# V through a DRAM scratch, long VectorE work moved, and a rebuilt head in a small ViT block

### What does this kernel compute?

```python
h = concat([cls, patches @ W.T + b], 1) + pos                 # 592 x 256
x = layernorm(h)                                              # eps 1e-5
q, k, v = (x @ W_n.T + b_n for n in "QKV")                    # 16 heads of 64
a = softmax(where(tril, q @ k.T / 8, -1e5))                   # 37 x 37 per image and head
h = h + sum_over_heads((a @ v) @ W_O) + b_O
quantize = lambda W: clip(round(W / (mean(abs(W)) + 1e-5)), -1, 1)
h = h + relu(layernorm(h) @ quantize(W1).T + b1) @ quantize(W2).T + b2   # hidden 1024
```

### What does the change do?

V tiles are stored to a DRAM tensor and read back by pairs of images (eight transfers of 36 keys and two of the last keys). Chunk 0 of the input comes in two transfers, the weights at its front; the constants come in one transfer behind the chunks and are added through a one-hot matrix with more rows; there are six warm-up matmuls for eight. Tile 0 is normalised by VectorE straight from PSUM, and its transposes stand ahead of tile 4's last embedding passes. The low part of V's weights moves from VectorE to GpSimd. The sums of magnitudes move behind the low parts of all tiles, the total's matmul behind projection 0, and the quantization is cut into quarters that are spread over the pairs. The output weights get storage of their own, and the transposes in the FFN move by one or two steps.

```diff
-KEYS = 32
...
+KEYS = SEQ - 1
+def emptied(at):
+    return {1: 3, 2: 2}.get(at, at + 1)
+LAST_TILE = [(2 * SEQ * (p + 1) - 1) // 128 for p in range(PAIRS)]
...
+FIRST = SEQ + 2
...
+PIECE = DIM + 256
...
-WARM = 8
...
+WARM = 6
...
+TILE_AFTER = {1: 2, 4: 3, 5: 4}
+COPY_AFTER = {1: 2, 3: 3, 4: 4}
...
+        v_rows = nc.dram_tensor("v_rows", (TOKENS, FF), F32, kind="Internal").ap()
...
+            sp.dma_start(xw_sb[:, 0, 0:PIECE], xw[0][:, 0:PIECE]).then_inc(ld_xw[KP], 16)
+            sp.dma_start(xw_sb[:, 0, PIECE:], xw[0][:, PIECE:]).then_inc(ld_xw[0], 16)
+            for k in range(1, KP):
                 sp.dma_start(xw_sb[:, k, :], xw[k]).then_inc(ld_xw[k], 16)
-                if k == 2:
-                    sp.dma_start(pos_sb[0:KEYS, :], pos[0:KEYS, :]).then_inc(ld_small, 16)
-                    sp.dma_start(pos_sb[KEYS:SEQ, :], pos[KEYS:SEQ, :]).then_inc(ld_small, 16)
-                    sp.dma_start(first_sb[0:1, :], cls).then_inc(ld_small, 16)
-                    sp.dma_start(first_sb[1:SEQ, :], tok_bias.broadcast_to([SEQ - 1, DIM])).then_inc(ld_small, 16)
+            sp.dma_start(first_sb[:, :], first_rows).then_inc(ld_small, 16)
...
+            def values_stored(i):
+                t, n = TILES[i]
+                sp.wait_ge(v_ready, emptied(2 * i + 1))
+                sp.dma_start(v_rows[t:t + n, :], Vt[0:n, i, :]).then_inc(v_stored[i], 16)
+            def values_of_pair(p):
+                at, b = 64 * (p % 2), p // 2 * 2
+                for i in range(LAST_TILE[p] + 1):
+                    sp.wait_ge(v_stored[i], 16)
+                sp.dma_start(Vc[at:at + KEYS, b:b + 2, :],
+                             v_rows[2 * SEQ * p:2 * SEQ * (p + 1), :].rearrange("(e s) n -> s e n", e=2)[0:KEYS]
+                             ).then_inc(vc_ready, 16)
+            def last_keys(side):
+                at = 64 * side + KEYS
+                sp.dma_start(Vc[at:at + 1, :, :].rearrange("p (g e) n -> p g e n", e=2),
+                             v_rows.rearrange("(g q e s) n -> q s g e n", g=4, q=2, e=2)[side][KEYS:SEQ]
+                             ).then_inc(vc_ready, 16)
+            values_stored(0)
+            p = 0
             for i in range(NT):
-                for n, copy in enumerate(value_copies(i)):
-                    if i < NT - 1 or n % 2 == 0:
-                        laid_out(sp, i, *copy)
+                if i < NT - 1:
+                    values_stored(i + 1)
+                while p < PAIRS and LAST_TILE[p] <= i:
+                    values_of_pair(p)
+                    p += 1
+            last_keys(0)
+            last_keys(1)
...
+            def values_weights_lo(half, k):
+                c = slice(half * 512, half * 512 + 512)
+                pool.wait_ge(wvh_done, k + 1)
+                pool.tensor_tensor(wv_lo[:, k, c], wv_sb[:, k, c], wv_hi[:, k, c].bitcast(F32),
+                                   ALU.subtract).then_inc(wv_ready, 1)
...
-            for i in range(NT):
-                inverse_root(i, rs0)
+            inverse_root(0, rs0)
+            inverse_root(1, rs0)
+            values_weights_lo(0, 0)
+            inverse_root(2, rs0)
+            values_weights_lo(0, 1)
+            values_weights_lo(1, 0)
+            values_weights_lo(1, 1)
+            inverse_root(3, rs0)
+            inverse_root(4, rs0)
...
-            pool.wait_ge(shift_ready, NT)
+            pool.wait_ge(shift_ready, NT - 1)
...
+            def inputs_hi(k, queue, a, b):
+                act.wait_ge(ld_xw[queue], 16)
+                act.activation(xw_hi[:, k, a:b], xw_sb[:, k, a:b], ACT.Copy).then_inc(xwh_done, 1)
+            inputs_hi(0, KP, 0, PIECE)
+            inputs_hi(0, 0, PIECE, XWC)
+            for k in range(1, KP - 1):
+                inputs_hi(k, k, 0, XWC)
+            inputs_hi(KP - 1, KP - 1, 0, PIECE)
+            inputs_hi(KP - 1, KP - 1, PIECE, XWC)
+            act.wait_ge(ld_small, 16)
+            act.wait_ge(filled, 5)
+            act.activation(first[0:FIRST, :], first_sb[:, :], ACT.Copy).then_inc(fh_done, 1)
...
             embedded(0)
             embedded(1)
-            normalised0(0)
+            transposed_hi(act, 0)
             embedded(2)
-            transposed_hi(act, 0)
             normalised0(1)
             normalised0(2)
+            transposed_hi(act, 1)
             embedded(3)
-            transposed_hi(act, 1)
-            values_out(0)
             transposed_hi(act, 2)
             embedded(4)
+            values_out(0)
+            normalised0(3)
+            values_out(2)
+            normalised0(4)
             values_out(1)
-            normalised0(3)
-            normalised0(4)
-            values_out(2)
             transposed_hi(act, 3)
             values_out(3)
             transposed_hi(act, 4)
...
-                act.wait_ge(wff_ready, 3)
...
+            dve.wait_ge(rows_of_ready, 4)
+            for part in range(2):
+                dve.tensor_copy(onehot[64 * part:64 * part + 64, :].rearrange("p (m s) -> p m s", m=IMAGES),
+                                rows_of[:, :].unsqueeze(1).broadcast_to([64, IMAGES, SEQ])).then_inc(onehot_ready, 1)
+            def inputs_lo(k, his, a, b):
+                dve.wait_ge(xwh_done, his)
+                dve.tensor_tensor(xw_lo[:, k, a:b], xw_sb[:, k, a:b], xw_hi[:, k, a:b].bitcast(F32),
                                   ALU.subtract).then_inc(xw_ready, 1)
-            def values_weights_lo(half, k):
-                c = slice(half * 512, half * 512 + 512)
-                dve.wait_ge(wvh_done, k + 1)
-                dve.tensor_tensor(wv_lo[:, k, c], wv_sb[:, k, c], wv_hi[:, k, c].bitcast(F32),
-                                  ALU.subtract).then_inc(wv_ready, 1)
+            inputs_lo(0, 1, 0, DIM)
+            inputs_lo(0, 2, DIM, XWC)
+            for k in range(1, KP - 1):
+                inputs_lo(k, k + 2, 0, XWC)
+            inputs_lo(KP - 1, KP + 1, 0, PIECE)
+            dve.wait_ge(fh_done, 1)
+            dve.tensor_tensor(first[64:64 + FIRST, :], first_sb[:, :], first[0:FIRST, :].bitcast(F32),
+                              ALU.subtract).then_inc(first_ready, 1)
+            inputs_lo(KP - 1, KP + 2, PIECE, XWC)
...
+                if i == 0:
+                    dve.wait_ge(h_ready, 1)
+                    dve.tensor_scalar(xn[0:n, t, :], B[0][0:n, 0:DIM], mv[0:n, t, 0:1], w,
+                                      ALU.subtract, ALU.mult).then_inc(xn_first, 1)
+                elif i < NT:
...
-            values_weights_lo(0, 0)
             together(variance0(0))
             together(variance0(1))
             together(refine0(0))
             together(variance0(2))
-            values_weights_lo(0, 1)
             transposed_lo(0)
             together(refine0(1))
             together(refine0(2))
             together(variance0(3))
-            values_weights_lo(1, 0)
-            values_weights_lo(1, 1)
             transposed_lo(1)
+            together(variance0(4))
             transposed_lo(2)
-            together(variance0(4))
             together(refine0(3))
             together(refine0(4))
+            transposed_lo(3)
+            transposed_lo(4)
+            for h in range(2):
+                dve.wait_ge(h_ready, h + 1)
+                dve.memset(S_BANK[h][:, :], 0.0).then_inc(zeros_ready, 1)
             sum_of_magnitudes(0)
-            transposed_lo(3)
             sum_of_magnitudes(1)
...
+                    dve.wait_ge(wff_ready, 4)
                 dve.tensor_scalar(below, src[:, :], gate[:, 2 + m:3 + m], None, ALU.is_lt).then_inc(below_done, 1)
                 yield
                 dve.wait_ge(below_done, m + 1)
-                for c in ((slice(0, 2048),), (slice(0, 1024), slice(1024, 2048)))[m]:
+                for c in (slice(n * 512, n * 512 + 512) for n in range(4)):
                     dve.scalar_tensor_tensor(dst[:, c], src[:, c], gate[:, m:m + 1], below[:, c],
                                              ALU.is_gt, ALU.subtract).then_inc(wff_ready, 1)
                     yield
...
+            keys(0, 0)
+            keys(0, 1)
             dve.wait_ge(total_done, 1)
             dve.tensor_scalar(gate[:, 0:2], TOTAL, 1.0 / (DIM * FF), EPS,
...
+            signs = chain(ternary(0), ternary(1))
+            for _ in range(3):
+                next(signs)
...
-                if j == 0:
-                    next(signs)
+                if j < 2:
                     next(signs)
                 for h in range(2):
                     sums(j, h)
                     inverse_sums(j, h)
-                    if j < PAIRS - 1:
+                    if 0 < j < PAIRS - 1:
                         keys(j + 1, h)
                 if j == 0:
-                    together(signs)
+                    keys(1, 0)
+                    keys(1, 1)
+                if j != 1 and j < 6:
+                    next(signs)
...
+            pe.wait_ge(xwh_done, 1)
+            embed(0, 0, (0,))
+            embed(1, 0, (0,))
```

(225 more changed lines are left out.)

47 lines of the change are left out of this document (11 added, 36 removed).

### What did one profiled run look like?

The page is one execution under the profiler, slowest core; times in us unless marked ns, Lnnn a source line. Parts: engine busy times, 40 slices in busy tenths (PEclk is TensorE's granted clock), DMA queues, the critical chain, the costliest instruction groups (busy, mean ns, idle before and its releaser), DMA issues.

```text
span 123.0 us, 4214 instructions
## 1 busy us (share of the span) xinstructions
PE 115.1 (94%) x1737; PEld 106.6 (87%) x1737; DVE 85.3 (69%) x207; ACT 63.6 (52%) x139; POOL 69.3 (56%) x96
## 2 busy tenths in 40 slices
PE   6999969996999989999999999999999999899990
PEld 6999967784976879999999999998999999799990
DVE  0369989998699896787877787777136898215382
ACT  4547757582332607283847484546220138966740
POOL 7336153199304966889999899536001147898000
PEclk9999999999999999999999999999999999999998
DMA  4999999963434571000000000000000000000014
GB/s 133 318 393 359 411 427 436 425 222 84 104 96 109 105 168 33 5 0 5 0 5 5 5 0 5 0 5 5 0 5 3 0 5 0 0 0 0 5 43 155
DMA packets 4002, 12.55 MB, mean 102 GB/s; under 512 B 935, under 2 KB 1601, under 8 KB 3472
## 3 DMA queue, kind: packets, MB, share of 16 engines
q1 hardware_dynamic: 3888, 12.03, 28.6%
q10 hardware_dynamic: 96, 0.26, 0.9%
HBM read 9.25 MB, written 0.61 MB: 80 GB/s over the span
## 4 chain that ended last, share of the span: by engine, by line
PE 73%; DVE 10%; SPq 5%; ACT 4%; DMA 2%; issue 2%; POOL 1%; DVEq 0%; ACTq 0%
PE bank L878 17%; PE bank L957 10%; PE bank L786 10%; PE bank L936 7%; PE bank L1001 6%; PE bank L1016 6%; SPq L242 5%; PE bank L818 5%; PE bank L906 4%; DVE absum L612 4%; PE bank L920 3%; PE bank L826 3%; DMA Vc<-Vt 2%; DVE xn_lo L600 2%; PE bank L798 1%
## 5 line engine op out<-in xcount | busy, mean ns | idle before, releaser
L878 PE MATMUL bank<-xn_hi,wqk_hi 128*128 128x296 f32 x64 | 20.5, 321 | 1.4 <-DVE xn_lo L600 1.2
L308 POOL TENSOR_TENSOR rs<-ve,power 128x1 f32<-128x1 f32 (+1 forms) x10 | 6.4, 643 | 22.7 <-DVE ve L566 22.7
L878 PE MATMUL bank<-xn_lo,wqk_hi 128*128 128x296 f32 x64 | 19.2, 300 | 0.0
L878 PE MATMUL bank<-xn_hi,wqk_lo 128*128 128x296 f32 x64 | 19.2, 300 | 0.0
L342 POOL TENSOR_TENSOR SM<-SM,top 128x296 f32<-128x296 f32 x16 | 11.6, 746 | 12.1 <-DVE top L698 11.7
L818 PE MATMUL bank<-wv_split,xn_hi 128*128 128x512 f32 (+1 forms) x40 | 13.9, 407 | 0.9 <-DVE xn_lo L600 0.9
L459 ACT ACTIVATE qk<-bank,cols 128x296 f32<-128x296 f32 x16 | 8.1, 507 | 12.3 <-PE bank L878 12.3
L878 PEld LDWEIGHTS bank<-xn_hi,wqk_hi 128*128 128x128 f32 x64 | 12.0, 188 | 2.5 <-DVE xn_lo L600 1.6
L465 ACT ACTIVATE z_hi<-bank,cols 128x296 fp32r<-128x296 f32 x16 | 7.3, 506 | 9.9 <-PE bank L936 9.9
L878 PEld LDWEIGHTS bank<-xn_hi,wqk_lo 128*128 128x128 f32 x64 | 12.0, 188 | 0.2 <-issue 0.2
L878 PEld LDWEIGHTS bank<-xn_lo,wqk_hi 128*128 128x128 f32 x64 | 12.1, 189 | 0.0
(11 more groups left out here) (90 smaller groups left out, 334.5 us busy)
## 6 DMA issues: line engine op xcount, KB each, us to landing
xw_sb<-in_xw SPq DMA_DIRECT2D x6, 424.0 KB, 5.4
w_sb<-in_w SPq DMA_DIRECT2D x2, 1024.0 KB, 11.8
wqk_sb<-in_wqk SPq DMA_DIRECT2D x1, 1536.0 KB, 16.0
Vc<-Vt SPq DMA_DIRECT2D x11, 128.0 KB
wv_sb<-in_wv SPq DMA_DIRECT2D x2, 512.0 KB, 7.5
wo_sb<-in_wo SPq DMA_DIRECT2D x1, 1024.0 KB, 18.9
wqk_sb<-in_wqk SPq DMA_DIRECT2D x1, 512.0 KB, 8.6
out<-late SPq DMA_DIRECT2D x4, 128.0 KB, 1.7
```

Source lines behind the costliest of these rows:

```text
L878: last = mm(J_BANK[half][:, 0:HALF], a[:, w], b[:, k, tok], start=(m == 0), stop=(m == len(terms) - 1))
```

### What were the times without the change?

| what | before |
|---|---|
| median of 3 runs (lowest, highest) | 124.92 us (124.63, 125.19) |
| the profiled execution: time, span | 125.14 us, 123.0 us |
| TensorE (PE) busy | 115.1 us, 94% |
| VectorE (DVE), GpSimd (POOL), ScalarE (ACT) busy | 85.3, 69.3, 63.6 us |
| PE busy, 0 to 17.50 / 17.50 to 29.52 / 29.52 to 49.43 us | 16.38 / 9.79 / 18.97 us |
| PE busy, 49.43 to 80.45 / 80.45 to 100.40 us | 31.02 / 19.72 us |
| the 16 issued pieces of the warm-up matmuls (L826) | 1.05 to 4.84 us |
| the 24 passes of projection 0 with the total's matmul (L878) | 29.52 to 33.39 us |
| the transfers of V on the chain of work that ended last | issue 4.9% of the span, then the last landing |
| GpSimd subtraction 128x512 (L320), mean | 1.29 us |
| granted TensorE clock, mean | 0.996 |

### Faster or slower?

Change in run time: +1.5%.

The changed kernel takes 127.33 us (median of 4 runs, 126.30 to 128.37) against 125.06 us before (4 runs, 124.63 to 125.47): 1.49% slower, ratio 1.0149 with a 95% interval of 1.0091 to 1.0208. The profiled execution took 127.57 us, its span is 125.8 us (123.0 before), and its mean granted clock is 0.986 (0.996 before). All four runs after the change have a mean clock of 0.972 to 0.986. TensorE's busy time hardly moved, 115.2 us for 115.1. Ratios leave out executions over 1.5% above the fastest of the same kernel, so where the clock matters the text also gives the runs one by one.

What follows compares the result with a forecast made beforehand. The prediction took PE (TensorE) to bound the kernel, 115.1 of 123.0 us busy. Gains of 0.7 + 0.1 - 0.2 + 0.6 + 0.5 = 1.7 us gave 123.2 us, range 121.7 to 124.6.

Steps and rivals of the forecast that it cites:

- That TensorE bounds the kernel and only its waits count: Whole kernel: PE busy 115.1 of 123.0 us, so only its few waits and an earlier first useful pass can shorten it.
- The head, 0.8 us to be gained: Before V's first pass: the 0.9 us wait nearly goes, counted 0.7 us; an earlier head start counted 0.1 us.
- The wait of 1.2 us before projection 0: Before projection 0: goes, but returns as about 1.5 us at the total's matmul; about zero, perhaps 0.2 us lost.
- the items foretold: The terms of the forecast along the kernel: 0.7 + 0.1 - 0.2 + 0.6 + 0.5 = 1.7 us gained.
- the 0.5 foretold in the FFN: In the FFN: the 0.6 us wait for the normalised tiles mostly goes, 0.5 us gained.
- the one on V's arrival: Between scores(0) and the first attention: V slightly earlier through DRAM, and with quantization spread 0.6 us gained.
- The way to the other side: First attention: V's last store and read-back each take twice 2.54 us, stalling 3 us beyond gains, 126.2 us; slower 0.10.

### Why was the prediction wrong?

The main cause of the outcome: V arrives 3.0 us after TensorE is ready for the first attention, and the clock that falls during this idle time costs another 1.4 us. A kernel with the change whose first attention took V's rows without waiting for the read-back took 123.14 us, where the change takes 127.33 and the kernel before took 125.41 beside it (125.06 beside the change); the DRAM scratch put alone into the kernel before took 128.54 us.

- That TensorE bounds the kernel and only its waits count: right but for the clock. Its busy time is 115.2 us after and 115.1 before, but the 1.4 us lost to the lower clock are not waits: they stand inside its busy time.
- The head, 0.8 us to be gained: wrong. V's first pass starts at 18.56 us, before at 18.44. The wait ahead of it (0.9 us) is gone, but the embedding itself ended later: the high part of chunk 1 of the input, which waits for the chunk's transfer, started at 6.55 us instead of 5.20, and TensorE waited 0.4 us for tile 0's normalisation.
- The wait of 1.2 us before projection 0 would go and return as 1.5 us for the sums: right. It is 1.40 us. What this wait costs was not settled by moving the total's matmul behind the next V tile: that gave 124.17 us, and V came 1.3 us sooner in it against an unmoved TensorE.
- The gains added up: by the items foretold, TensorE was to be ready for the first attention 1.2 us earlier, and was 0.6 us earlier (48.5 for 49.1 us). From the first attention to the end, with the clock's 1.4 us taken off, 0.7 us came, for the 0.5 foretold in the FFN.
- The step that failed is the one on V's arrival: "Fewer issues against a DRAM round trip should come out slightly earlier." The old path took 9.0 us from the last copy to the attention, mostly nine issues of about 0.65 us and one landing of 2.54. The new one takes 11.1 us: a store that lands after 4.52 us, 2.9 us of issues (one of them 1.59), and a read-back of 3.66 us. In the old order of the work, too, the DRAM route alone moved the first attention from 49.43 to 50.69 us. I saved the issues and did not price the two landings, although they are in series with everything that follows. The sign was lost there: without the wait for V the time lies in the range (123.14 us, for 121.7 to 124.6), though not by the items foretold, since the head gave nothing.
- The way to the other side that I named (the transfers in series taking twice 2.54 us each, 126.2 us) was the case that came, at a tenth of the chances. It still fell short by 1.1 us (127.33 measured), since it had no term for the clock. In the changed kernel half a projection took 2.99 us for 1.84 right after the wait, at a granted clock of 0.58. With matmuls of no use run in the gap the kernel took 126.11 us, and in the profiled execution the same half took 1.83 us at 1.00. The Trainium skill, "TensorE: Matmul & The Clock Gate", Part 1, says of this clock that "the default state is throttled, and activity releases the throttle." The trace agrees with it: 0.79 and 0.58 after the idle time and 1.00 after the busy one.

On the two transfers in series the Trainium skill, "DMA: Bandwidth & Descriptors", Anatomy of one DMA, gives a fixed cost of about 2.0 us to each on GpSimd's path, most of it the receipt from the memory written. The transfers here were issued by SyncE, and the traces show 4.1 to 4.7 us for the store of 320 KB and 3.7 to 4.7 us for the last read-back; no run splits a landing into such parts.

One more of my assumptions fell in the runs. With the old copies put back into the new order the kernel took 128.18 us, no better than the change: 35 copies are issued back to back in 24.4 us from the first tile on, the first tile came 2.3 us later than before, and V landed at 51.9 us. So in the new order the DRAM route is not the slower one: either route delivers V 3 us after TensorE could use it. In the old order the copies kept TensorE waiting 0.3 us and the DRAM route 1.8. So the detour delays V in the old order, and the new order delays the copies; the old order of V's passes was not put back alone.

Open: what makes the landings 4 us long (with four of the sixteen images copied straight, the last copy still took 4.1 us, and the time was 125.80 us), and when the clock stays. A wait of 1.8 us lost it in the profiled execution of the DRAM scratch alone, and one of 1.9 us kept it in that with the total's matmul moved, so between these two the length of the wait does not decide. The parts of the detour trade against each other: from the landing of the last store to that of the last read-back it was 6.6 us in the changed kernel, with the issue of 1.59 us and a landing of 3.66, and 6.3 us in the three other kernels that wait for the whole read-back, where that issue took 0.29 us and the landing 4.7.

### What carries over to other kernels?

When a transfer is replaced by a store and a read-back, price the path from the last producer to the first consumer: two landings and the issues between them, against the time that the consumer has until it needs the data; bytes and issue counts saved earlier do not count there. A stream of copies issued back to back is the opposite case: here its end was set by its first tile, so a reordering that delayed the first tile by 2.3 us made the last copy land at 51.9 us instead of 49.4. A wait of some microseconds on a busy TensorE can cost more than its length: here 3.0 us of wait cost another 1.4 us in the matmuls behind it, which ran in part at the lower clock.

### What did the runs show of the hardware?

- The issue of one copy from SBUF to SBUF took SyncE about 0.7 us (24.40 us for 35 copies). In the changed kernel that of a store took 0.32 to 0.35 us, that of a read-back by pairs 0.29 to 1.59 us (median 0.33), and that of the last keys 0.66 us.
- From the end of V's last copy out of PSUM to the first attention, the store and the read-back through DRAM took 10.5 to 11.1 us in the four kernels that wait for the whole read-back.
- After 3.0 us without matmuls the granted clock was 0.79 and then 0.58 over the next 5 us, 1.4 us lost. After 1.5 us of matmuls and 1.0 us idle it stayed at 1.00. Of two kernels whose TensorE waited 1.8 and 1.9 us, the first lost the clock and the second did not.
- The same six matmuls of ones took 2.93 us at the kernel's start and 1.50 us in its middle, where the granted clock was 1.00.
